# Clearing the future keys of the last group's second pair on VectorE, beside GpSimd

## The chip, the cores and the metric

The kernel runs on the 8 cores of one Trainium2 chip. Two cores share one of the four batches; each holds the whole batch of 512 tokens for the first part of the work and ends with its own 256 tokens. Nothing passes between the cores, so each runs through its own queue of instructions. The time is device microseconds of the slowest core, and the figure compared is the median of several executions.

## What is computed

A "macaron" block of three stages over x of shape (4, 512, 128):

```python
x = x + 0.5 * ffn(layernorm(x))     # causal attention with 16 heads of 8, then a 4-expert MoE
x = x + cosine_attention(layernorm(x))
x = x + 0.5 * ffn(layernorm(x))     # the same block again
```

What matters here is the causal mask inside `ffn`:

```python
scores = jnp.einsum('bhqd,bhkd->bhqk', q, k) / np.sqrt(HEAD_DIM)
causal = jnp.tril(jnp.ones((t, t), dtype=bool))
scores = jnp.where(causal, scores, -jnp.inf)
attn = jax.nn.softmax(scores, axis=-1)
```

The kernel does not put minus infinity into the scores that go to the softmax. It takes the exponential of all of them and then sets the results of future keys to zero.

## The kernel before

The kernel makes three passes over `ffn` (`item` 0, 1 and 2; `LAST` is 2), each over 256 queries. The last pass covers the core's own tokens, every second token of the batch. All engines walk one list, `SCHEDULE`, written out by hand as the string `MERGE`: each engine takes from it the events that concern it, in that order, and waits on semaphores for the others.

In a pass the 16 heads are 8 pairs and 4 groups (`NG`), each group of two pairs (`GROUP`). For each group of the last pass TensorE computes the keys-by-queries scores in four units (`PER_GROUP`): units 0 and 1 hold key tiles 3, 1 and 0 of the first and the second pair, units 2 and 3 hold key tile 2 of the first and the second pair. ScalarE (`exponential`, L799) turns each unit's scores into `pT` in SBUF. A unit's number over the whole pass is 4 times the group plus its number, so the last group has units 12 to 15.

Then the future keys are cleared. With every second token, only the first 64 queries (`STEP`) of each 128-key tile need it, and `OWN_DIAGONALS` says where they lie. GpSimd does it in `later_keys`: an int32 multiplication of the bits of `pT` by flags of one or zero (`own_keep`), at L688. A unit of the first two takes two such instructions, one of 128x256 and one of 128x128 elements, a unit of the last two takes one of 128x128. For a group that is six instructions on GpSimd's queue, in the order of the units.

TensorE then multiplies by the values, in two parts for a group: `SUM30` (key tiles 0, 1 and 3 of both pairs, 24 matmuls) and `SUM31` (key tile 2, 8 matmuls), both at L1056. The first waits until the semaphore `own_causal` says that the units up to 13 are cleared, the second until 15 is. ScalarE copies the sum (L742), TensorE transposes it (`T_OUT1`, L911), VectorE divides (`divide`, L1495 and L1498), and the output projection and the experts follow, with one thing always waiting for the one before.

VectorE takes these events of the last group in this order: `T_MAX3` (the shifted queries, L1485), unit 12, unit 13, `T_OUT0` (the division of the first two groups, L1495 and L1498), units 14 and 15, and later `T_OUT1`. Before the change the units mean nothing to it.

Of the kernel before, what the change touches and what calls it, by code (L numbers as in the profile page):

```python
# [19 lines left out]
I32 = mybir.dt.int32  # L20
ALU = mybir.AluOpType
# [3 lines left out]
P = 128  # L25
# [6 lines left out]
NG = NH // 4  # L32
# [7 lines left out]
GROUP = NPAIR // NG  # L40
# [7 lines left out]
N_PASS, LAST = len(ITEM_OF), len(ITEM_OF) - 1  # L48
# [3 lines left out]
STEP = P // PER_BATCH  # L52
# [44 lines left out]
GROUP_UNITS = tuple(tuple(tuple((pair, kt, at) for kt, at in unit) for unit in units for pair in range(GROUP)) for units in PAIR_UNITS)  # L97
# [5 lines left out]
OWN_DIAGONALS = (((0, 2), (256, 1)), ((512, 1),))  # L103
PER_GROUP = tuple(len(units) for units in GROUP_UNITS)
# [13 lines left out]
def keys_seen(item, qt):  # L118

    return T // TILES * (qt + 1) if item == LAST else P * (FIRST_TILE[item] + qt + 1)  # L120


def causal_part(item, part):
# [155 lines left out]
def program(nc, x_in, out, w):  # L279
    ctx = ExitStack()  # L280
    with ctx:
        def sb(name, shape, dt=F32):
            return ctx.enter_context(nc.sbuf_tensor(name, shape, dt))

        def sem(name):
            return ctx.enter_context(nc.semaphore(name))
# [42 lines left out]
        u = sb("u", [P, NT, D])  # L329
# [6 lines left out]
        own_mask = sb("own_mask", [P, T], BF16)  # L336
        own_seen = sb("own_seen", [P, STEP], BF16)
        own_keep = sb("own_keep", [P, 2, STEP], I32)
        mid_u = sb("mid_u", [P, NT, D + 1])
        n = sb("n", [P, NT, D])  # L340
        stats = sb("stats", [P, NT, 6])
# [35 lines left out]
        pT = sb("pT", [P, 2, 4, PCOLS])  # L377
# [67 lines left out]
        dve_step = signal("dve_step")  # L445
        causal = signal("causal", NG * GROUP)
        own_causal = sem("own_causal")
        own_keep_ready = sem("own_keep_ready")

        n_made, mid_u_made = [[signal(f"{name}_by_{engine}", NT // 2) for engine in ("dve", "act")] for name in ("n", "mid_u")]  # L450
# [93 lines left out]
        def scores(item, what, unit):  # L544

            return SCORE_AT[what, unit, item]
# [34 lines left out]
        def _(pool):  # L581
# [96 lines left out]
            def later_keys(unit):  # L678

                g, u = divmod(unit, PER_GROUP[LAST])  # L680
                i, k = scores(LAST, "score", unit)
                pool.wait_ge(*sc_free[i].at(0, k))
                if unit == 0:
                    pool.wait_ge(own_keep_ready, 1)
                pair = GROUP_UNITS[LAST][u][0][0]
                for at, n in OWN_DIAGONALS[u // GROUP]:
                    bits = pT[:, g % 2, 2 * pair:2 * pair + 2, at:at + n * STEP].bitcast(I32)
                    ins = pool.tensor_tensor(bits, bits, own_keep[:, 0:n, :].rearrange("p n q -> p (n q)").unsqueeze(1).to_broadcast([P, 2, n * STEP]), ALU.mult)  # L688
                ins.then_inc(own_causal, 1)
# [13 lines left out]
            for what, k, item in SCHEDULE:  # L703
                if k == "OWN":
                    place_own()
                elif what == "score" and causal_part(item, k % PER_GROUP[item] // GROUP):
                    future_keys(item, k)
                elif what == "score" and item == LAST:
                    later_keys(k)
                elif what == "mid_moments":  # L710
                    pool.wait_ge(*mid_pow_in.at(0, k + 1))
                    pool.tensor_tensor(mid_out[:, k, :, :].rearrange("p k t -> p (k t)"), mid_in[:, k, :, :].rearrange("p k t -> p (k t)"),
                                       half_pow[:, 0:4], ALU.pow).then_inc(mid_pow_out.sem, 1)
                elif what == "base":
                    mid_base(k)
                elif what == "moments":
                    input_power(item, pow_out, slice(NT, 2 * NT))
                    if item == 0:
                        gathers(0, Q_PARTS)
                elif what == "u":  # L720
                    input_power(item, u_pow_out, slice(0, NT))
                elif what != "work":
                    continue
                elif k == "LATENT":
                    if item:
                        pool.wait_ge(*read_out(item - 1, "LATENT"))
                    power(item, pow_in, pow_out, 2, factor_lat, powin_lat, 4)
                    if item == 0:
                        gathers(1, K_PARTS)
                    else:  # L730
                        keep_flags()
                elif k == "WO":
                    power(item, back_pow_in, back_pow_out, 1, powout_b, powin_b, TILES)
                    base(item)
# [161 lines left out]
        def _(pe):  # L896
# [164 lines left out]
            def stage(item, name):  # L1061
# [62 lines left out]
                if name.startswith("SUM"):  # L1124
                    g, part = int(name[3]), int(name[4])
                    first = PER_GROUP[item] * g + GROUP * part
                    if item == LAST:
                        pe.wait_ge(own_causal, first + GROUP)
                    elif not causal_part(item, part):
                        for i, k in last_of(item, "score", range(first, first + GROUP)):  # L1130
                            pe.wait_ge(*sc_free[i].at(0, k))
                    else:
                        pe.wait_ge(*causal.at(item, GROUP * (g + 1)))
                    return weighted_sum(item, g, part)
# [142 lines left out]
        def _(dve):  # L1277
# [3 lines left out]
            def then(ins):  # L1281

                ins.then_inc(dve_step.sem, 1)
                dve.wait_ge(*dve_step.at(0, next(steps)))
# [182 lines left out]
            def split_max(item, g):  # L1467
# [9 lines left out]
                                      high_bits[:, 0:1].unsqueeze(2).to_broadcast([P, tiles, heads]), ALU.bitwise_and))  # L1477
                V_.tensor_tensor(rest, whole, leading, ALU.subtract).then_inc(max_ready.sem, 1)

            def shift_queries(item, g):  # L1480

                i, first = bank_of(item, f"T_MAX{g}"), FIRST_TILE[item] * P
                stack = qs[ITEM_OF[item]][:, g, first:first + OWN]
                dve.wait_ge(*filled(item, f"T_MAX{g}"))
                V_.tensor_tensor(stack.bitcast(F32R), stack, W[i][:, 0:OWN], ALU.add).then_inc(w_free[i].sem, 1)  # L1485
# [148 lines left out]
            def run(what, k, item):  # L1634
                if k == "LATENT_W":
                    latent_weights()
                elif k == "CENTER":
                    latent_reduction()
                elif what == "u":
                    residual_shift(item)  # L1640
                elif what == "affine":
                    affine_rows()
                elif what == "wq":
                    query_weights()
                elif what == "idle":
                    idle_experts()
                elif what == "gate":
                    gate_weights()
                elif what == "first":
                    first_weights(k)  # L1650
                elif k == "OWN":
                    split_own()
                elif what == "mid_moments":
                    mid_moments(k)
                elif what == "mid_norm":
                    mid_norm(k)
                elif what == "rnorm":
                    reciprocal_norm(k)
                elif what == "attend":
                    attended(k)  # L1660
                elif what in ("split_q", "split_k"):
                    split(item, "qk".index(what[-1]))
                elif what == "split_x":
                    split_input(item)
                elif what == "moments":
                    input_moments(item)
                elif what == "norm":
                    norm(item)
                elif what == "zn":
                    latent_norm(item)  # L1670
                elif what == "max":
                    maxima(item, k)
                elif what == "nmax":
                    split_max(item, k)
                elif what == "mask":
                    mask(item, k)
                elif what == "finish":
                    finish(item)
                elif what != "work":
                    return  # L1680
                elif k.startswith("DOTS"):
                    similarity(item, int(k[4:]))
                elif k == "LATENT":
                    latent(item)
                elif k in ("Q", "K"):
                    rope(item, k)
                elif k.startswith("T_MAX"):
                    shift_queries(item, int(k[5:]))
                elif k.startswith("T_OUT"):
                    divide(item, int(k[5:]))  # L1690
                elif k == "WO":
                    residual(item)
                elif k == "LOGIT":
                    choose(item)
                elif k == "FROW":
                    norm2(item)
# [69 lines left out]
```

## Time and profile before

| | us |
|---|---|
| median of 3 executions | 216.76 |
| the three | 215.28, 216.76, 216.87 |
| the profiled execution | 215.21 |
| span of its slowest core (core 7) | 213.5 |
| spans of its other cores | 209.4 to 213.2 |

| engine, core 7 | busy us | share of the span |
|---|---|---|
| TensorE | 181.2 | 85% |
| VectorE | 118.5 | 55% |
| ScalarE | 92.1 | 43% |
| GpSimd | 52.0 | 24% |

The shares are averages over stages with different limits, and the change touches one stage of some three microseconds near 183 us. It is read from single instructions there, not from the shares. The device time is some 1.7 us longer than the span of the slowest core (215.21 against 213.5), which is what lies around the program.

### The profile page before, as it was taken

How to read it: one execution, taken by the hardware profiler on the slowest of the kernel's cores; microseconds unless marked ns; L12 is line 12 of the kernel's file. 1: busy time of each engine (PE TensorE's matmuls, PEld its weight loads, DVE VectorE, ACT ScalarE, POOL GpSimd, SP SyncE). 2: the span in 40 equal slices, each digit the busy share in tenths (PEclk: the TensorE clock that was granted, in tenths of full speed). 3: DMA queues.
4: the chain of work that ended last, by engine and by line, in shares of the span. 5: the costliest groups of instructions: out<-in, count | busy, mean ns of one | idle time of the engine just before them, and what ended most of it. 6: DMA issues, size and time to landing. Idle time of an engine off the chain costs nothing. (4 is left out here: it accounts for less than half of the span.)

```text
span 213.5 us, 3879 instructions; the slowest of 8 cores (209.4 to 213.5 us)
## 1 busy us (share of the span) xinstructions
PE 181.2 (85%) x1387; PEld 118.5 (56%) x1387; DVE 118.5 (55%) x467; ACT 92.1 (43%) x173; POOL 52.0 (24%) x126
## 2 busy tenths in 40 slices
PE   2999798478986999899999999877898997677994
PEld 1543465223443445569979966644543645344994
DVE  4449498997877343442544136275779783136110
ACT  3052729300226569556536625221443637412452
POOL 7780001700323215400201021014000546620000
PEclk9999999758999699999999999999999999999799
DMA  2599000000000000000000000000000000000000
GB/s 61 119 185 297 18 0 0 2 0 5 0 0 0 3 0 5 0 3 0 0 3 2 0 3 0 0 0 3 0 0 2 2 3 0 3 0 0 3 0 25
DMA packets 3770, 3.97 MB, mean 19 GB/s; under 512 B 1572, under 2 KB 3240, under 8 KB 3496
## 3 DMA queue, kind: packets, MB, share of 16 engines
q1 hardware_dynamic: 3752, 3.74, 7.2%
q8 instruction: 11, 0.18, 0.3%
q14 instruction: 7, 0.06, 0.1%
HBM read 3.60 MB, written 0.13 MB: 17 GB/s over the span
## 5 line engine op out<-in xcount | busy, mean ns | idle before, releaser
L799 ACT ACTIVATE pT<-score 128x768 f32<-128x768 f32 (+2 forms) x40 | 30.4, 814 | 30.9 <-PE score L1230 30.9
L1248 PE MATMUL score<-w,hid 128*128 128x128 f32 x192 | 31.1, 286 | 0.5 <-ACT hid L892 0.2
L1463 DVE CUSTOM_DVE_ANT_0 score<-score,mask_q 128x128 f32<-128x128 f32 (+3 forms) x64 | 29.2, 522 | 3.7 <-PE score L1211 3.6
L1188 PE MATMUL work<-mask_q,ident_b 128*128 128x512 bf16 x99 | 28.6, 426 | 0.4 <-DVE own_rest L1348 0.4
L1248 PEld LDWEIGHTS score<-w,hid 128*128 128x128 f32 x192 | 26.1, 196 | 1.3 <-ACT hid L892 1.3
L892 ACT ACTIVATE hid<-work,b 128x256 f32<-128x256 f32 x38 | 17.9, 474 | 18.8 <-PE work L936 18.8
L668 POOL TENSOR_SCALAR_AFFINE_SELECT pT<-pT 128x256 f32<-128x256 f32 x32 | 13.0, 437 | 34.6 <-ACT pT L799 34.6
L1211 PE MATMUL score<-ks,qs 32*128 32x256 f32 (+3 forms) x96 | 16.6, 433 | 3.5 <-DVE row_max L1463 2.0
L1056 PE MATMUL work<-pT,v 128*32 128x256 f32 (+3 forms) x320 | 17.3, 343 | 2.3 <-POOL pT L668 1.2
L1463 DVE CUSTOM_DVE_ANT_0 score<-score,own_mask 128x512 f32<-128x512 f32 (+1 forms) x32 | 17.0, 588 | 3.9 <-PE score L1211 3.9
L688 POOL TENSOR_TENSOR pT<-pT,own_keep 128x128 int32<-128x128 int32 (+1 forms) x24 | 12.4, 547 | 25.7 <-ACT pT L799 25.7
L1188 PE MATMUL score<-mask_q,ident_b 128*128 128x512 bf16 x54 | 14.6, 385 | 4.3 <-DVE row_max L1463 4.2
L1188 PEld LDWEIGHTS work<-mask_q,ident_b 128*128 128x128 bf16 x99 | 10.1, 109 | 12.0 <-issue 5.0
L934 PE MATMUL work<-xe,w 128*128 128x256 f32 x38 | 14.5, 381 | 0.7 <-DVE xe_low L1565 0.7
L1211 PEld LDWEIGHTS score<-ks,qs 32*128 32x128 f32 x96 | 7.6, 192 | 13.2 <-issue 7.5
L1230 PE MATMUL score<-qs,ks 32*128 32x256 f32 (+3 forms) x160 | 11.7, 314 | 2.4 <-ACT pT L799 1.3
L1463 DVE DVE_READ_ACCUMULATOR2_ANT row_max<- 128x1 f32 x96 | 13.5, 140 | 0.0
L1565 DVE SCALAR_TENSOR_TENSOR xe<-chosen,n2T_high 128x256 fp32r<-128x256 bf16 x12 | 5.1, 425 | 14.9 <-PE work L936 11.4
L1056 PEld LDWEIGHTS work<-pT,v 128*32 128x32 f32 x320 | 8.5, 112 | 8.2 <-issue 1.6
L1230 PEld LDWEIGHTS score<-qs,ks 32*128 32x128 f32 x160 | 7.8, 189 | 7.8 <-issue 6.1
L935 PE MATMUL work<-xe_low,w 128*128 128x256 f32 x38 | 11.0, 289 | 0.0
L936 PE MATMUL work<-xe,w 128*128 128x256 f32 x38 | 10.9, 287 | 0.0
(247 smaller groups left out, 299.1 us busy)
## 6 DMA issues: line engine op xcount, KB each, us to landing
hid<-in_W1T SPq DMA_DIRECT2D x1, 1024.0 KB
w<-in_W2T SPq DMA_DIRECT2D x1, 1024.0 KB, 10.6
x_rows<-in_x SPq DMA_DIRECT2D x1, 256.0 KB, 2.9
cos<-in_cos SPq DMA_DIRECT2D x1, 256.0 KB, 3.9
turned_sin<-in_sin SPq DMA_DIRECT2D x2, 128.0 KB, 3.9
own_cos<-in_own_cos SPq DMA_DIRECT2D x1, 128.0 KB, 9.8
own_turned_sin<-in_own_sin SPq DMA_DIRECT2D x2, 64.0 KB, 9.4
pick_own<-in_pick_own SPq DMA_DIRECT2D x1, 128.0 KB, 8.5
```

Of the source, the lines that this page charges most:

```text
L668: ins = pool.affine_select(out=tile, in_=tile, compare_op=ALU.is_ge, fill=0.0, base=0, pattern=[[0, tile.shape[1]], [1, P]], channel_multi ...
L688: ins = pool.tensor_tensor(bits, bits, own_keep[:, 0:n, :].rearrange("p n q -> p (n q)").unsqueeze(1).to_broadcast([P, 2, n * STEP]), ALU. ...
L799: nc.scalar.activation(dst, src, ACT.Exp, scale=SCALE).then_inc(sc_free[i].sem, 1)
L892: nc.scalar.activation(hid[:, c % 4, 0:OWN], W[i][:, 0:OWN], ACT.Relu, bias=b1[:, c:c + 1])\
L934: pe.matmul(bank[:, 0:cols], high, x_high, start=True, stop=False)
L935: pe.matmul(bank[:, 0:cols], high, x_low, start=False, stop=False)
L1056: last = pe.matmul(bank[32 * j:32 * j + 32, q0:q0 + seen], v[:, col:col + 32], pT[:, g % 2, j, at:at + seen], start=(kt == 0 and g % 2 == ...
L1188: pe.matmul(bank[:, :], ident_b[:, :], mask_q[:, :], start=True, stop=True)
L1211: last = pe.matmul(SC[i][:, j, to:to + cols], q_rows[:, (first + qt) * P:(first + qt + 1) * P], k_rows[:, 0:cols], start=True, stop=True)
L1230: last = pe.matmul(SC[i][:, j, at:at + seen], k_rows[:, k0:k0 + P], q_rows[:, base + q0:base + OWN], start=True, stop=True)
L1248: last = pe.matmul(accum_y[:, t * P:(t + 1) * P], hid[:, c % 4, t * P:(t + 1) * P], w2[:, c, :], start=False, stop=(c == NCH - 1 and t == ...
L1463: ins = V_.tensor_tensor_reduce(SC[i][:, j, to:to + cols], SC[i][:, j, to:to + cols], masks[:, T - cols:T], 1.0, LOWEST, ALU.add, ALU.max, ...
```

## The change

In the last group of the last pass, the units of the second pair (13 and 15) are cleared by VectorE. It works with a bitwise and against a tile of all-ones or all-zeros words, `own_all_bits`, which it builds itself from `own_seen` in unit 13's event, ahead of the wait for the scores. GpSimd skips the two units. TensorE waits for GpSimd's count without them, and in the last group also for VectorE's.

```diff
+def by_vector(item, unit):
+
+    g, u = divmod(unit, PER_GROUP[item])
+    return item == LAST and g == NG - 1 and u % GROUP == 1
...
                 elif what == "score" and item == LAST:
-                    later_keys(k)
+                    if not by_vector(item, k):
+                        later_keys(k)
...
                     if item == LAST:
-                        pe.wait_ge(own_causal, first + GROUP)
+                        units = range(first + GROUP)
+                        pe.wait_ge(own_causal, len([unit for unit in units if not by_vector(item, unit)]))
+                        if g == NG - 1:
+                            pe.wait_ge(own_causal_v, part + 1)
...
+            def later_keys(unit):
+
+                g, u = divmod(unit, PER_GROUP[LAST])
+                i, k = scores(LAST, "score", unit)
+                pair = GROUP_UNITS[LAST][u][0][0]
+                if u < GROUP:
+                    then(V_.tensor_scalar(own_all_bits[:, :, :], own_seen[:, :].unsqueeze(1).to_broadcast([P, 2, STEP]), 0.0, -1.0, ALU.is_ge, ALU.mult))
+                dve.wait_ge(*sc_free[i].at(0, k))
+                for at, n in OWN_DIAGONALS[u // GROUP]:
+                    bits = pT[:, g % 2, 2 * pair:2 * pair + 2, at:at + n * STEP].bitcast(I32)
+                    ins = V_.tensor_tensor(bits, bits, own_all_bits[:, 0:n, :].rearrange("p n q -> p (n q)").unsqueeze(1).to_broadcast([P, 2, n * STEP]),
+                                           ALU.bitwise_and)
+                ins.then_inc(own_causal_v, 1)
...
+                elif what == "score":
+                    if by_vector(item, k):
+                        later_keys(k)
```

## Rows read from the trace of the kernel before

**Rows 1.** The page's head, and the view of the cores (span, granted TensorE clock).

```profile
span 213.5 us, 3879 instructions; the slowest of 8 cores (209.4 to 213.5 us)
...
core 4: 209.4 us, clock 0.974
...
core 7: 213.5 us, clock 0.960
```

**Rows 2.** The chain of waits, 150 to 190 us, core 7: start, length, what.

```profile
181.21 1.03 ACT pT L799
...
182.31 2.25 POOL pT L688 x4
...
184.61 1.34 PE work L1056 x32
...
186.03 0.39 ACT oT_raw L742
```

**Rows 3.** Timeline of GpSimd, 182.2 to 185.2 us: start, length, engine, line, instruction.

```profile
182.31 0.73 POOL L688 TENSOR_TENSOR pT<-pT,own_keep 128x256 int32<-128x256 int32 x1 [0.22 <-ACT pT L799]
183.01 0.45 POOL L688 TENSOR_TENSOR pT<-pT,own_keep 128x128 int32<-128x128 int32 x1
...
183.42 0.72 POOL L688 TENSOR_TENSOR pT<-pT,own_keep 128x256 int32<-128x256 int32 x1
184.11 0.45 POOL L688 TENSOR_TENSOR pT<-pT,own_keep 128x128 int32<-128x128 int32 x1
...
184.93 0.45 POOL L688 TENSOR_TENSOR pT<-pT,own_keep 128x128 int32<-128x128 int32 x1
```

**Rows 4.** Timeline of ScalarE, 182.1 to 183.5 us.

```profile
182.13 1.02 ACT L799 ACTIVATE pT<-score 128x1024 f32<-128x1024 f32 x1
...
183.04 0.39 ACT L799 ACTIVATE pT<-score 128x256 f32<-128x256 f32 x1
```

**Rows 5.** Timeline of TensorE and VectorE, 181 to 188 us (in brackets: idle before it, releaser).

```profile
181.70 0.26 DVE L1495 RECIPROCAL recip<-work 128x16 f32<-128x16 f32 x1 [2.52 <-PE work L911]
181.99 0.36 DVE L1498 TENSOR_TENSOR o<-work,recip 128x64 f32<-128x64 f32 x2
...
182.64 1.29 PE L1056 MATMUL work<-pT,v 128*32 128x256 f32 x32
184.61 1.29 PE L1056 MATMUL work<-pT,v 128*32 128x256 f32 x32 [0.67 <-POOL pT L688]
...
187.00 0.26 DVE L1495 RECIPROCAL recip<-work 128x16 f32<-128x16 f32 x1 [4.66 <-PE work L911]
```

**Rows 6.** VectorE's groups by form: xcount, busy us, mean ns of one, idle before.

```profile
L1553 DVE TENSOR_TENSOR n2T_low<-n2T,n2T_high 128x256 f32<-128x256 f32 x3 | 1.3, 426 | 0.1
...
L1552 DVE TENSOR_SCALAR n2T_high<-n2T,high_bits 128x256 int32<-128x256 int32 x3 | 1.1, 354 | 0.1
...
L1352 DVE TENSOR_TENSOR own_parts<-own_rest,own_parts 24x128 bf16<-24x128 f32 x1 | 0.3, 280 | 0.0
```

**Rows 7.** Three lines' own views: durations in ns as min/median/max, first and last start.

```profile
L1478 DVE TENSOR_TENSOR max_parts<-row_max,max_parts x12: 174/176/656, 28.6 to 178.0; 128x8 f32<-128x8 f32 x12
...
L1341 DVE TENSOR_TENSOR w<-hid,esim x4: 693/734/827, 34.7 to 67.1; 128x512 fp32r<-128x512 f32 x4
...
L668 POOL TENSOR_SCALAR_AFFINE_SELECT pT<-pT x15: 401/406/852, 61.4 to 79.8; 128x256 f32<-128x256 f32 x15
```

**Rows 8.** Timelines of GpSimd and VectorE together, at 168.4 and at 67.2 us.

```profile
168.22 0.73 POOL L688 TENSOR_TENSOR pT<-pT,own_keep 128x256 int32<-128x256 int32 x1
...
168.32 0.66 DVE L1478 TENSOR_TENSOR max_parts<-row_max,max_parts 128x8 f32<-128x8 f32 x1
...
66.93 0.41 POOL L668 TENSOR_SCALAR_AFFINE_SELECT pT<-pT 128x256 f32<-128x256 f32 x1 [4.01 <-ACT pT L799]
...
67.11 0.77 DVE L1341 TENSOR_TENSOR w<-hid,esim 128x512 fp32r<-128x512 f32 x1
...
67.30 0.85 POOL L668 TENSOR_SCALAR_AFFINE_SELECT pT<-pT 128x256 f32<-128x256 f32 x1
```

**Rows 9.** Two-microsecond stretches of core 7: busy by engine, PEclk, DMA share, GB/s.

```profile
194.00:196.00 2.00, 1.17 (x7) 0.86 (x7) 1.53 (x5) 0.28 (x1) 0.00 (x0) 1.00 0.00 0
...
198.00:200.00 2.00, 2.00 (x12) 2.00 (x11) 0.76 (x2) 0.60 (x2) 0.00 (x0) 0.50 0.00 0
...
202.00:204.00 2.00, 2.00 (x21) 2.00 (x19) 0.76 (x2) 1.13 (x3) 0.00 (x0) 1.00 0.00 0
```

More of the change, by code:

```diff
@@ L338, in program @@
         own_keep = sb("own_keep", [P, 2, STEP], I32)
+        own_all_bits = sb("own_all_bits", [P, 2, STEP], I32)
         mid_u = sb("mid_u", [P, NT, D + 1])
@@ L447, in program @@
         own_causal = sem("own_causal")
+        own_causal_v = sem("own_causal_v")
         own_keep_ready = sem("own_keep_ready")
```

## The prediction

> **What bounds the kernel now.** Three views, in this order. The view of the cores says where to look: core 7 is the slowest, 213.5 us of the execution's 215.21, at a mean granted clock of 0.960; core 4 has 0.974 and 209.4 us [rows 1]. The chain of waits says whether the changed work lies on the path at all. It does: from the last group's exponential the chain runs over four instructions of L688 on GpSimd (182.31 to 184.56), then to TensorE's sum and ScalarE's copy [rows 2]. The timelines give the size of that wait, and it is the number that matters most. TensorE is still busy with the sums of the group before from 182.64 to 183.93 and starts the last group at 184.61, after 0.67 us of idle time [rows 5]. However early the keys are cleared, the last sum can't start before 183.93 plus the 0.03 to 0.05 us that lies between a release and a start (184.56 to 184.61). **So the change can win at most 0.64 us**, 0.3% of 215.21: behind it lies one string of dependent steps whose lengths stay as they are, and nothing else of the kernel is touched.
>
> **GpSimd's part.** Its six instructions go in pairs of units [rows 3]: unit 12 takes 182.31 to 183.46 (0.73 and 0.45, the second starting before the first has ended), unit 13 the two from 183.42 to 184.56, and one each for units 14 and 15 (0.45) ends at 184.96 and 185.38. The change removes the two of unit 13 and the one of unit 15. Unit 12 still ends at 183.46. Unit 14 can follow at once, since its exponential ends at 183.43 [rows 4], and ends near 183.9 undisturbed.
>
> **VectorE's part.** It gets four instructions and two waits.
> Building `own_all_bits` (128x128, one input): the nearest row is L1552, 0.354 us for 128x256, and I take 0.3 [rows 6]. It costs nothing, because VectorE stands idle for 2.52 us before 181.70 [rows 5]; without that cover it would cost its 0.3.
> Clearing unit 13 (256 and 128 columns): no row shows an AND of two tiles in SBUF at this size. The nearest is L1553, a subtraction of two such tiles, 0.426 for 256; L1352 took 0.280 for 128 [rows 6]. Issued back to back, the second adds somewhat less than its length, as in L1498, where two of 0.22 took 0.36 together [rows 5]. So 0.43 plus 0.2 is 0.63 us. Lower bound 0.35 plus 0.2 (L1552's price for the first), upper bound GpSimd's own 1.13.
> Unit 13's exponential ends at 183.15 [rows 4], and GpSimd's start at 182.31 behind an end of 182.24 [rows 2] gives 0.07 us for the step over. VectorE starts at 183.22 and, undisturbed, ends at 183.85. That is before TensorE is free, and the last sum starts at 183.97.
>
> **Two engines at the same bits.** This is the step that can spoil it. L1478 reads two tiles of SBUF and has only 8 columns. Most of its twelve instructions took 0.176 us, and one took 0.656 [rows 7]: that one started at 168.32, while a GpSimd instruction ran from 168.22 to 168.95, and ended at 168.98 [rows 8]. The other direction shows too. L1341 on VectorE, also two tiles of SBUF, waited at 67.11 for the GpSimd instruction of 66.93 to 67.34, then ran to 67.88; the next GpSimd instruction, from 67.30, took 0.852 instead of 0.406 and ended 0.27 after it [rows 7, 8]. So two such instructions do not run at the same time; they take turns, one instruction each, and the one that waits ends about its bare streaming time after the other.
> Worked through: VectorE's first AND arrives at 183.22, in the middle of unit 12's second instruction, and gets its turn at 183.46. From 67.34 to 67.88 is 0.54 us for 512 columns, so 256 take 0.28: it ends at 183.74. Unit 14 on GpSimd has been waiting since 183.5, before VectorE's second AND, so I give it the next turn: the spacing of two 128-column instructions at L688 is 0.41 (184.11 to 184.52), its streaming part some 0.3, so it ends at 184.04. The second AND (128 columns, 0.14 to 0.17) ends at 184.2. The last sum starts at 184.25, against 184.61: **a gain of 0.36 us**. If VectorE's second AND goes ahead of unit 14, it ends at 183.95 and the gain is 0.61.
> The Trainium skill has this as a rule, in "SBUF — State Buffer", section "Who interferes with whom": a VectorE instruction with two SBUF inputs contends with a GpSimd instruction that reads SBUF, and "Whoever issues first gets the shared pair for the whole instruction; the other **fully blocks**". By that rule the gain is 0.36 as above, without it 0.64; the trace agrees, with 0.656 against 0.176 us.
>
> **What is queued behind.** On VectorE the division of the first half (`T_OUT0`, 181.70 to 182.35) now stands behind unit 13's wait and starts near 184.2 instead. It takes 0.65 us [rows 5]. Nobody waits for it before `T_OUT1`, which needs its bank and comes after the last sum, near 185.6. Unit 15's AND stands behind it: 184.2 plus 0.65 plus some 0.25 is 185.1. TensorE wants it when the 24 matmuls of the first part are done, about three quarters of the 1.34 us [rows 2] after their start, 184.25 plus 1.0, so 185.25. It is in time, by 0.1 to 0.15 us only. The second division, at 187.00, finds VectorE free either way. TensorE has two more waits, both passed when it comes to them or ended by the same events; I cost them at nothing, and at 0.03 us each if they are not.
>
> **Sum.** Removed from the path: 0.67 us of idle time, of which 0.64 can go. Given back: 0.28, for the turns. Net 0.36, so 215.21 becomes 214.85. The profiled execution stands 1.5 us below the median of the runs shown, 216.76; the same 0.36 off the median gives 216.4.
>
> **Rivals.**
> *Undisturbed, or VectorE's two ANDs in one go.* For it: the two are issued back to back. Against it: the turns taken at 67 and 168 us. The last sum at 183.97 to 184.0, gain 0.61 to 0.64, time 216.15.
> *The AND is slow, and the tail is longer than before.* No row shows this operation with a repeated operand. Let its price be k times mine. Unit 15's AND then ends at 183.22 + 0.63k + 0.65 + 0.25k. Before, the second part of the sum started about 184.61 + 1.0 = 185.6; this is reached at k = 2, and from there on the tail is longer than before, though the last sum itself still starts at 184.5. At k = 2.5 (1.6 us for unit 13, more than GpSimd's own 1.13 with the turns of 0.28 on top) unit 15 ends at 186.1, 0.5 us late: 217.2. Against it: plain VectorE instructions of this size in the profile lie between 0.35 and 0.43 [rows 6].
> *The wait goes elsewhere and nothing changes.* If unit 15 comes late by what unit 13 gained (0.36 plus its margin of 0.1, so from 0.5 us of delay on), the time is 216.76. The margin is thin, but the delay would have to come from a further turn, and GpSimd has none left to take after unit 14.
> *TensorE's clock.* The granted clock of core 7 is 0.50 from 198 to 200 us and 1.00 from 202 on; before the fall TensorE was busy for 1.17 of 2 us (194 to 196) [rows 9]. In the low stretch 12 matmuls are done in 2 us, in the high one 21. Cores 4 and 7 do the same work, and span times clock is 204.0 for one and 205.0 for the other, so some 3 of the 4.1 us between them are clock [rows 1]. The change moves everything behind 184 us by a third of a microsecond and leaves the lengths there as they are, so a core may gain or lose such a stretch without a reason in the change. That would be 1 to 3 us either way, and is the only way past 1%.
>
> **How the numbers follow.** Turns taken, gain 0.36: 0.45. In one go or undisturbed, 0.61 to 0.64: 0.30. Nothing changes: 0.07. Slow and, longer: 0.07. Clock decides: 0.11, split somewhat to the short side. The predicted time is that of the first, 216.4. The executions shown already lie between 215.28 and 216.87; the range takes the shorter of them less 0.64 and the longer plus most of the slow case's 0.5, so 214.6 to 217.3, and leaves most of the clock's case outside. A difference of less than about 1% can hardly be told from none in a few executions of this kernel. All the cases but the clock's lie within it: faster by over 1% 0.07, within 1% 0.89, slower by over 1% 0.04.
>
> **What would show it.** Right: the chain of waits has L688 no longer with four instructions ahead of the last sum but with two, and VectorE's new line instead; TensorE's idle time before its last 32 matmuls falls from 0.67 to about 0.3; unit 14 at L688 lasts some 0.5 to 0.6 in place of 0.45; VectorE's first AND lasts some 0.52, more than 0.43. Wrong: both at their undisturbed lengths (no turns); a gap between the 24 and the 8 matmuls (unit 15 late); VectorE's first AND above 0.8 us while GpSimd is idle. What would make the prediction wrong altogether is a low-clock stretch more or less on the slowest core.

## The result, and the profile after

| | before | after |
|---|---|---|
| median, 22 executions each | 216.76 us | 214.78 us |
| lowest to highest | 214.81 to 217.40 | 214.24 to 217.11 |
| executions above 216 us | 15 of 22 | 4 of 22 |
| ratio, with its 95% interval | | 0.9946 [0.9924, 0.9968] |

The ratio is taken over executions that nothing disturbed; the few in which the cores of one die ran at a clearly lower clock are left out, here and in the experiments. The change makes the kernel faster by 0.54%, 1.2 us, with 0.7 to 1.6 in the interval. That is within 1%, but it is more than the 0.64 us that I had called the most it could win. The two medians lie further apart, 2.0 us, because the executions of both kernels fall into two groups, below 216 us and above, and the median passes from the upper group to the lower one; the means of the same executions, 216.43 and 215.11, lie 1.3 us apart.

The chain of waits of the changed kernel, slowest core (core 4), around the last group's sum:

```profile
182.94 1.95 ACT pT L808 x2
...
184.99 0.10 DVE pT L1502
185.08 0.32 issue
185.40 0.55 DVE pT L1502
185.95 0.14 issue
186.09 1.33 PE work L1065 x32
```

Where [rows 2] had four instructions of GpSimd, there are now two of VectorE and none of GpSimd; its part shows only in the 0.32 us of "issue" between VectorE's two ANDs, in which the first of them is not yet done. Single instructions, from the timelines of the same core:

```profile
184.04 0.74 POOL L696 TENSOR_TENSOR pT<-pT,own_keep 128x256 int32<-128x256 int32 x1 [0.21 <-ACT pT L808]
184.74 0.47 POOL L696 TENSOR_TENSOR pT<-pT,own_keep 128x128 int32<-128x128 int32 x1
184.99 0.49 DVE L1502 TENSOR_TENSOR pT<-pT,own_all_bits 128x256 int32<-128x256 int32 x1 [3.42 <-ACT pT L808]
185.24 0.56 POOL L696 TENSOR_TENSOR pT<-pT,own_keep 128x128 int32<-128x128 int32 x1
185.40 0.54 DVE L1502 TENSOR_TENSOR pT<-pT,own_all_bits 128x128 int32<-128x128 int32 x1
...
186.09 1.29 PE L1065 MATMUL work<-pT,v 128*32 128x256 f32 x32 [0.42 <-DVE pT L1502]
...
186.42 0.28 DVE L1502 TENSOR_TENSOR pT<-pT,own_all_bits 128x128 int32<-128x128 int32 x1
```

Unit 14 on GpSimd takes 0.56 us where its like took 0.45 [rows 3]. VectorE's 128-column AND takes 0.54 beside it and 0.28 alone (unit 15, at 186.42). TensorE's idle time before its last 32 matmuls is 0.42 us, on all eight cores 0.41 or 0.42, where it was 0.67 [rows 5]. So the path through this stage is 0.26 us shorter, and about 0.9 us of the gain must be elsewhere. It is in the clock. The view of the cores after:

```profile
core 0: 212.1 us, clock 0.966
core 1: 213.0 us, clock 0.960
...
core 4: 215.1 us, clock 0.944
core 5: 212.9 us, clock 0.949
```

Cores 4 and 5 differ in one thing behind the last sum. Two-microsecond stretches of core 4, then of core 5 (busy by engine with the number of instructions, then PEclk):

```profile
200.00:202.00 2.00, 2.00 (x11) 2.00 (x11) 0.76 (x2) 0.54 (x2) 0.00 (x0) 0.52 0.00 0
```
```profile
200.00:202.00 2.00, 2.00 (x20) 2.00 (x19) 0.00 (x0) 1.31 (x3) 0.00 (x0) 1.00 0.00 0
```

Core 4 has a stretch at half of TensorE's clock near 200 us, like core 7 before [rows 9], and does 11 matmuls where core 5 does 20. The row of core 5's last sum puts a price on it:

```profile
185.59 1.29 PE L1065 MATMUL work<-pT,v 128*32 128x256 f32 x32 [0.41 <-DVE pT L1502]
```

From the last sum's start to the span's end it is 215.1 - 186.09 = 29.0 us on core 4 and 212.9 - 185.59 = 27.3 on core 5: **one such late low stretch costs 1.7 us here**, six times what the idle time gave. Over all cores of the ten profiled executions it is 28.6 to 29.2 us with such a stretch and 27.0 to 27.5 without. In the ten profiled executions of this study a core has a late low stretch exactly when its mean clock is near 0.960 or 0.944 (80 cores of 80). That makes it countable in every execution, whose mean clocks are all recorded: 94 of 144 cores of the kernel before (the 18 executions beside the first experiments below), 26 of 176 of the changed one (22). The time is that of the slowest of eight cores, so the share of cores turns into a share of executions. In 11 of the 18 the slowest core was one at 0.944, in the changed kernel in 4 of the 22. In the profiled executions the cores at 0.944 have longer low stretches near 40 to 60 us as well, and without the late one such a core shows 0.949 or 0.950. Counted by these values, as many cores have the earlier ones in both kernels, 13 of 144 and 15 of 176, but the late stretch followed on all 13 before and on 5 of the 15 after.

### The profile page after: what moved, and what is told of

Read it like the earlier page. It is cut to its first block and busy times, and to the rows that moved or that the text cites. A ratio compares the mean times of both kernels' runs of the same rounds, so it can differ in the third digit from the quotient of the medians.

```text
span 215.1 us, 3883 instructions; the slowest of 8 cores (209.9 to 215.1 us)
## 1 busy us (share of the span) xinstructions
PE 183.4 (85%) x1387; PEld 119.1 (55%) x1387; DVE 120.2 (56%) x471; ACT 92.2 (43%) x173; POOL 50.7 (24%) x123
## 5 line engine op out<-in xcount | busy, mean ns | idle before, releaser
L1475 DVE CUSTOM_DVE_ANT_0 score<-score,mask_q 128x128 f32<-128x128 f32 (+3 forms) x64 | 29.2, 521 | 4.0 <-PE score L1223 4.0
L1200 PE MATMUL work<-mask_q,ident_b 128*128 128x512 bf16 x99 | 29.3, 435 | 0.4 <-DVE own_rest L1360 0.4
L1065 PE MATMUL work<-pT,v 128*32 128x256 f32 (+3 forms) x320 | 17.8, 351 | 2.1 <-POOL pT L676 1.2
L696 POOL TENSOR_TENSOR pT<-pT,own_keep 128x128 int32<-128x128 int32 (+1 forms) x21 | 11.1, 556 | 25.8 <-ACT pT L808 25.7
```

The lines of the kernel that those rows point to most:

```text
L1065: last = pe.matmul(bank[32 * j:32 * j + 32, q0:q0 + seen], v[:, col:col + 32], pT[:, g % 2, j, at:at + seen], start=(kt == 0 and g % 2 == ...
L1200: pe.matmul(bank[:, :], ident_b[:, :], mask_q[:, :], start=True, stop=True)
L1475: ins = V_.tensor_tensor_reduce(SC[i][:, j, to:to + cols], SC[i][:, j, to:to + cols], masks[:, T - cols:T], 1.0, LOWEST, ALU.add, ALU.max, ...
```

## The experiments

All were timed in five rounds beside the kernel before: the first four together (its median there 216.50), the last four together (216.37).

**The changed kernel again.**

> The changed kernel as it is, as the standard for the three beside it. Theory T (turns on the path, and the rest of the difference in median from where TensorE's low-clock stretches fall): the idle time before the last 32 matmuls is 0.42 us as in the trace of the changed kernel, against 0.67 before; the time is 0.2 to 0.6% under the kernel before, more than 0.26 us explain, and the slowest cores of its runs have three low stretches (mean clock near 0.944) in fewer runs than those of the kernel before. Rival N (the surplus is chance of the runs taken): 0.1 to 0.2% under, with mean clock near 0.944 as often as before.

Measured: 214.88 us, ratio 0.9927 [0.9896, 0.9957]; idle time 0.42 us. The late stretch was on 6 of 48 cores, beside 94 of 144 of the kernel before, and no execution had a slowest core at 0.944. The gain of 0.73% is a little above the 0.6% that I had expected at most. Rival N falls: this is no accident of a few executions.

**GpSimd waits its turn.** A wait in GpSimd's `later_keys`:

```diff
+                if unit == N_SCORE[LAST] - GROUP:
+                    pool.wait_ge(own_causal_v, 1)
```

> GpSimd waits for VectorE's unit 13 before it starts unit 14; nothing else differs. Theory T: VectorE's second AND has no GpSimd instruction to take turns with, so it lasts 0.28 us in place of 0.54 and ends 0.26 us sooner; the idle time before the last 32 matmuls falls from 0.42 to about 0.10 us, and unit 14 on GpSimd lasts 0.45 and is in time. VectorE's first AND still waits for unit 12's second instruction (0.49). Rival P (0.54 is the AND's own price with its repeated operand): the idle time stays at 0.42, and unit 14 comes 0.5 us later.

Measured: 214.46 us, ratio 0.9909 [0.9878, 0.9940], late stretch on 0 of 40 cores. Line and timelines of its slowest core:

```profile
L1504 DVE TENSOR_TENSOR pT<-pT,own_all_bits x3: 278/282/492, 184.6 to 185.8; 128x128 int32<-128x128 int32 x2, 128x256 int32<-128x256 int32 x1
...
185.45 0.46 POOL L698 TENSOR_TENSOR pT<-pT,own_keep 128x128 int32<-128x128 int32 x1 [0.62 <-DVE pT L1504]
...
185.45 1.29 PE L1067 MATMUL work<-pT,v 128*32 128x256 f32 x32 [0.16 <-DVE pT L1504]
```

The second AND falls from 0.54 to 0.28 us and unit 14 from 0.56 to 0.46: the turns are shown, and rival P falls. The idle time is 0.16, not 0.10. The AND ended where expected, but TensorE starts 0.15 us after it, as in the chain above ("0.14 issue"), where it started 0.04 us after GpSimd.

**A third AND ahead of the last sum.**

```diff
+                if u < GROUP:
+                    ins = V_.tensor_tensor(idle_bits[:, :, :], own_all_bits[:, :, :], own_all_bits[:, :, :], ALU.bitwise_and)
                 ins.then_inc(own_causal_v, 1)
```

> VectorE does one more AND of 128x128 into a tile nobody reads, after unit 13's two and ahead of their signal, so that the last sum starts about as late as in the kernel before. Theory T: the third AND adds 0.2 to 0.28 us, the idle time is 0.65 to 0.70 us, and the time and the share of runs whose slowest core has a mean clock near 0.944 are those of the kernel before. Rival S (something else in the change, such as its instructions or semaphores, shortens the time): it stays 0.3 to 0.5% under the kernel before although the gap is back.

Measured: 216.26 us, ratio 0.9987 [0.9962, 1.0011]; late stretch on 65 of 96 cores. The view of its cores and the timeline of the slowest:

```profile
core 4: 213.0 us, clock 0.960
...
core 7: 213.7 us, clock 0.960
```
```profile
184.84 1.29 PE L1066 MATMUL work<-pT,v 128*32 128x256 f32 x32 [0.62 <-DVE idle_bits L1506]
```

The idle time is 0.62, a little under the expected 0.65. In 7 of the 12 executions the slowest core was one at 0.944, beside 11 of 18. **Putting 0.2 us back ahead of the last sum gives back 1.3 us, against the changed kernel of the same rounds, and the old share of late stretches**, with everything else of the change still there. Rival S falls.

**The second pair left uncleared.**

> The clearing of units 13 and 15 is left out (GpSimd skips them as in the change, VectorE does nothing, TensorE waits for their exponentials instead), so the second pair of the last group keeps its future keys. It is the floor of any version that moves this work off the path. Theory T: idle time before the last 32 matmuls 0.02 to 0.05 us, since TensorE is then its own bound; the tail ends 0.63 us sooner than before and 0.38 sooner than in the changed kernel. Rival B (the last sum is held by something besides the clearing): an idle time above 0.1 us.

Measured: 213.55 us, ratio 0.9878 [0.9845, 0.9911]; late stretch on 0 of 48 cores.

```profile
183.10 2.38 PE L1065 MATMUL work<-pT,v 128*32 128x256 f32 x64
```

Both sums now run as one stretch of 64 matmuls, in 2.38 us, less than the two parts' 1.29 each. The last sum starts before the end of the one ahead as the timeline draws it, 0.86 us earlier than in the kernel before when both are set against unit 13's exponential. Nothing but the clearing held it (rival B falls), but the 0.64 us that I had called the most that could be won was too low by 0.2.

**A delay behind the last sum.** The changed kernel, with one AND more in `divide`:

```diff
+                if item == LAST and half == 1:
+                    V_.tensor_tensor(idle_bits[:, :, :], own_all_bits[:, :, :], own_all_bits[:, :, :], ALU.bitwise_and)
                 then(V_.reciprocal(recip[:, 0:tiles, :, :], bank[:, :, :, :, HD]))
```

> The changed kernel, with one more AND of 128x128 on VectorE into a tile nobody reads, ahead of the reciprocal of the second division, behind the last sum. The last sum starts as early as in the change; what follows comes about 0.2 us later, nearly as late as before. Theory L (whether a core's clock falls near 196 us depends on where the work behind the last sum stands against the times at which the clock can fall): the share of cores with the late low stretch (mean clock near 0.960 or 0.944) rises from about 0.15 to over 0.4 and the time to 216.0 to 216.5. Rival I (the idle time ahead of the last sum decides): the share stays near 0.15 and the time is the changed kernel's plus 0.2, so 215.1.

Measured: 216.0 us, ratio 1.0000 [0.9970, 1.0031]; late stretch on 54 of 88 cores, beside 122 of 208 of the kernel before in these rounds. Its slowest core:

```profile
186.13 1.29 PE L1066 MATMUL work<-pT,v 128*32 128x256 f32 x32 [0.42 <-DVE pT L1503]
...
188.52 0.29 DVE L1523 TENSOR_TENSOR idle_bits<-own_all_bits 128x128 int32<-128x128 int32 x1 [1.78 <-PE work L921]
188.73 0.25 DVE L1524 RECIPROCAL recip<-work 128x16 f32<-128x16 f32 x1
```

The idle time ahead of the last sum is still 0.42, as in the change, and yet the gain is gone, as closely as five rounds tell (0.3% either way). The 0.2 us stands at 188.5 now. Rival I falls: it is not the idle time at 184 that keeps the clock down later, but when the work behind the last sum comes.

**Less work behind the last sum.** The kernel before, without the bias of the gate in the last pass:

```diff
-                then(V_.tensor_tensor(scored, scored, gate_b[:, :].unsqueeze(1).to_broadcast([P, tiles, NE]), ALU.add))
+                if item != LAST:
+                    then(V_.tensor_tensor(scored, scored, gate_b[:, :].unsqueeze(1).to_broadcast([P, tiles, NE]), ALU.add))
```

> The kernel before, with the addition of gate_b in the last pass left out (one small VectorE instruction behind the last sum, 0.17 us and its wait), so the last pass chooses its experts without that bias. The idle time of 0.67 us ahead of the last sum stays. Theory L: the late low stretch goes from about 0.65 of the cores to under 0.35, and the time falls by more than the 0.2 us taken out, to 215.0 to 215.7. Rival I: the share stays near 0.65 and the time falls by 0.2, to 216.3.

Measured: 215.03 us, ratio 0.9959 [0.9931, 0.9986]; late stretch on 22 of 88 cores, beside 122 of 208 of the kernel before.

```profile
186.16 1.29 PE L1056 MATMUL work<-pT,v 128*32 128x256 f32 x32 [0.68 <-POOL pT L688]
```

The idle time of 0.68 us is untouched, none of the change is in it, and 0.2 us less of VectorE's work at another place brings 0.9 us. This is the same effect without the change.

**Unit 15 back on GpSimd.**

```diff
-    return item == LAST and g == NG - 1 and u % GROUP == 1
+    return item == LAST and g == NG - 1 and u == 1
...
-                            pe.wait_ge(own_causal_v, part + 1)
+                            pe.wait_ge(own_causal_v, 1)
```

> The changed kernel with unit 15 back on GpSimd; only unit 13 on VectorE. Theory T: unit 15 follows unit 14 on GpSimd and ends 1.3 us after unit 13's exponential, while the second part of the sum wants it at 2.2; the last sum still starts at 1.20. So the same time as the changed kernel (214.9) and the same 0.42 us of idle time: only unit 13's move is worth anything. Rival Q (both units matter): the 8 matmuls of the second part start later and the time is 0.1 us or more longer.

Measured: 214.65 us, ratio 0.9946 [0.9920, 0.9972]; idle time 0.42 us; late stretch on 11 of 88 cores.

```profile
184.90 1.29 PE L1065 MATMUL work<-pT,v 128*32 128x256 f32 x32 [0.42 <-DVE pT L1502]
```

The 32 matmuls last 1.29 us as before, so the second part's 8 did not wait. Unit 13's move is all of the gain in this stage; unit 15's is worth nothing that can be seen here.

**A faster version.** VectorE also takes unit 12's 128 columns, and GpSimd waits for both units before unit 14:

```diff
+                if unit == N_SCORE[LAST] - GROUP:
+                    pool.wait_ge(own_causal_v, 2)
...
-                for at, n in OWN_DIAGONALS[u // GROUP]:
+                for at, n in OWN_DIAGONALS[u // GROUP][:1 if unit == N_SCORE[LAST] - 2 * GROUP else None]:
```

> A version meant to be faster: VectorE also takes unit 12's 128-column part, and GpSimd starts unit 14 only when VectorE has done with units 12 and 13. Theory T: with no GpSimd instruction beside them, unit 13's two ANDs take 0.43 and 0.28, the last sum starts 0.78 to 0.80 us after unit 13's exponential instead of 1.20 (0.94 in the version with the wait alone, e2_gate14), idle time about 0.02 us, no late low stretch, time 0.15 us under e2_gate14: 214.3. Rival P2 (the first AND takes 0.49 by itself): start at 0.85 or later.

Measured: 214.03 us, ratio 0.9912 [0.9878, 0.9945]; late stretch on 0 of 40 cores. VectorE's timeline and TensorE's, slowest core:

```profile
183.18 0.85 DVE L1504 TENSOR_TENSOR pT<-pT,own_all_bits 128x128 int32<-128x128 int32 x1 [2.49 <-ACT pT L810]
...
184.02 0.42 DVE L1504 TENSOR_TENSOR pT<-pT,own_all_bits 128x256 int32<-128x256 int32 x1
...
183.48 2.61 PE L1067 MATMUL work<-pT,v 128*32 128x256 f32 x64
```

The first AND waits beside GpSimd's 256 columns (0.85 us for 128 columns), where nobody needs it yet; the one of 256 columns then takes 0.42 us alone, which was 0.49, so rival P2 falls. The two sums run through as 64 matmuls, with 0.02 us between them. It has the lowest median of the versions that compute everything, but its ratio can't be told from that of the single wait (0.9909): with the late stretch gone in both, what is left between them is the 0.14 us by which the last sum starts sooner here (0.80 us after unit 13's exponential, in place of 0.94), and that is below what five rounds tell apart.

## Why the prediction was right, and where it was not

**The stage itself** went as worked out. TensorE waited for GpSimd there; with unit 13's exponential as zero, VectorE's second AND was to end at 184.2 - 183.15 = 1.05 us and ended at 185.94 - 184.88 = 1.06. The turns came in the order I gave them: VectorE's first AND, unit 14, VectorE's second. The lengths were 0.49, 0.56 and 0.54. For the first two the prediction had "0.52" and "0.5 to 0.6"; the third is the 0.28 of an undisturbed AND and its wait, which the gate on unit 14 took away. One of the signs did not come: two instructions of L688 were to stay in the chain of waits, and the chain goes past GpSimd altogether, from unit 13's exponential straight to VectorE.

**The step from VectorE to TensorE was mis-sized.** I priced every release at 0.05 us, from GpSimd's row in the chain (184.56 to 184.61). From VectorE it is 0.14 to 0.15, in the changed kernel and in the version with the wait. The chain of the kernel before already had that price, a little earlier:

```profile
177.99 0.19 DVE max_parts L1478
178.17 0.14 issue
178.31 0.41 PE work L961 x2
```

The last sum starts 1.20 us after unit 13's exponential, not 1.10, and the gain of the stage is 0.26, not 0.36. The rival "undisturbed" gave 0.61 to 0.64 on the same wrong price.

**Two smaller terms were off and hidden.** Building `own_all_bits` took 0.74 us, not 0.3 (it ended at 181.56, 0.07 us after GpSimd's instruction of 180.75 to 181.49; whether it waited for a turn there was not tried). VectorE's idle time covered it: the trace has 3.42 us of it before the first AND. And 0.64 us was no ceiling: with the clearing left out the last sum starts 0.86 us earlier.

**The step that failed is the clock's.** The prediction said that the change "moves everything behind 184 us by a third of a microsecond", and that "a core may gain or lose such a stretch without a reason in the change". The first half is right, the second wrong: because of that shift most cores lose the stretch. Its chance was 0.11, and it was counted as noise around the sum when it was the largest term of it, about 0.9 of the 1.2 us. The share of cores with the late stretch follows the time at which the work behind the last sum arrives, wherever the fifth of a microsecond is put in or taken out:

| kernel | work behind the last sum | cores with the late stretch | ratio |
|---|---|---|---|
| before | | 94 of 144, 122 of 208 | 1 |
| change | 0.26 earlier | 26 of 176 | 0.9946 |
| change, again | 0.26 earlier | 6 of 48 | 0.9927 |
| change, unit 15 back | 0.26 earlier | 11 of 88 | 0.9946 |
| change, third AND ahead | 0.05 earlier | 65 of 96 | 0.9987 |
| change, AND behind | 0.05 earlier | 54 of 88 | 1.0000 |
| before, less behind | 0.2 earlier from 191.6 on | 22 of 88 | 0.9959 |
| change, unit 14 gated | 0.52 earlier | 0 of 40 | 0.9909 |
| faster version | 0.66 earlier | 0 of 40 | 0.9912 |
| left out | 0.86 earlier | 0 of 48 | 0.9878 |

So the predicted 216.4 lies 1.6 us above the measured median, 214.78, inside the range of 214.6 to 217.3, whose lower end came from the shorter executions shown and the larger gain of the stage, not from this. That it lies inside is luck: the stage accounts for 0.26 us of it, and the rest came by a step that the sum put at nothing. "Within 1%" held, by the ratio.

When the clock falls is bound to the work only within a few tenths of a microsecond: in the profiled executions that show the stretch it begins 12.2 to 12.6 us after the last sum's start. That is not yet in the steps that wait for one another on VectorE. In the change's core 4 the last of these ends at 196.44, TensorE was busy for 1.28 and 1.20 of 2 us (194 to 198) around them, and the clock falls at 198.5, when TensorE has been at the experts without a gap since 197.72:

```profile
198.40:198.50 0.10, 0.10 (x3) 0.10 (x2) 0.00 (x0) 0.00 (x0) 0.00 (x0) 1.00 0.00 0
198.50:198.60 0.10, 0.10 (x3) 0.10 (x2) 0.00 (x0) 0.00 (x0) 0.00 (x0) 0.51 0.00 0
```

How little decides it can be read from the same traces, by the distance from a core's first fall of the clock, near 40 us, to the start of its last sum. For core 7 of the kernel before the fall is at 39.83, in the stretch where the mean is no longer 1.00 and not yet 0.50:

```profile
39.80:40.00 0.20, 0.00 (x0) 0.00 (x0) 0.20 (x3) 0.00 (x0) 0.20 (x2) 0.56 0.00 0
```

That makes 184.61 - 39.83 = 144.78 us. On 70 of the 80 cores the first low stretch has one and the same length, and they can be compared:

| kernels | cores with the late stretch | cores without |
|---|---|---|
| work behind the last sum as before (eight traces, 58 cores) | 10, at 144.59 to 144.84 | 48, at 143.38 to 144.54 |
| 0.2 us less behind (7 cores) | 1, at 144.74 | 6, up to 144.71 |
| 0.2 us more behind (5 cores) | 4, from 144.41 on | 1, at 143.90 |

So there is one limit, between 144.54 and 144.59 us. With 0.2 us of work taken out behind the sum it lies higher, between 144.71 and 144.74, and with 0.2 us put in it lies lower, at 144.41 or below. The eight cores of the kernel before stand within 0.7 us of one another, 144.15 to 144.84, with the limit in their midst. This is why a quarter of a microsecond takes most of the late cores across it.

The Trainium skill says in "TensorE: Matmul & The Clock Gate", section "Part 1: The HAM clock gate", that activity is judged in windows that run free of the kernel. By that rule the same quiet steps can fall on either side of a limit, and 0.2 us can decide it for most cores at once only if the cores stand alike against the windows. The traces agree, by the 0.7 us; why the cores stand so alike was not tried.

## What to carry to other kernels

When the granted clock has a stretch that only some cores or executions show, a shift of the work ahead of it by some tenths of a microsecond is not neutral. Count the cores that have it, before and after, and price the shift with it. Of two engines that work beside each other on SBUF with two inputs each, give the one on the path its turns by letting the other wait. And take the step from a release to a start from the row of the engine that releases.

## What was not expected of the hardware

- VectorE's last instruction and TensorE's first matmul behind it lie 0.14 to 0.15 us apart, GpSimd's and TensorE's 0.05.
- An AND with a repeated operand costs what a plain subtraction does: 0.42 us for 256 columns (0.426 in [rows 6]) and 0.28 for 128.
- A late stretch at half clock costs 1.7 us of this kernel, and 0.2 us more or less of work ahead of it moves its share of cores between 0.15 to 0.25 at one end and 0.6 to 0.7 at the other.
